# A mixer and FFN layer on eight cores: the order of TensorE's steps in a pair, and dependent steps a pair later

## The chip, the cores and the metric

One Trainium2 chip (trn2), eight cores, one launch. Each core computes 128 of the 1024 tokens (2 sequences of 512). The metric is the device time of the slowest core, in microseconds; lower is better.

## The reference

One layer of a Mamba-2 kind of mixer with a residual and a layernorm, then a gated FFN with a residual and a layernorm, cut to what matters:

```python
proj = einsum('bsd,ed->bse', x, in_proj_w)      # gate 8192 | hBC 8192 + 2*1024 | dt 128
hBC = silu(causal_conv4(hBC) + conv_b)          # hs (128 heads x 64), B and C (8 groups x 128)
dt = clip(softplus(dt + dt_bias), 0, 100);  A_cum = cumsum(dt * -exp(A_log)) in chunks of 128
Y_diag = (C . B) * exp(segsum(A dt)) @ (hs * dt)             # inside a chunk
Y_off  = C @ state of the chunks before * exp(A_cum)
y = Y_diag + Y_off + hs * D;   g = y * silu(gate)
out = (g * rsqrt(mean(g*g per group) + eps) * norm_w) @ out_proj_w.T
x = layernorm(x + out)
# W = base + mean|w - base| * sign(w - base), for w1, w2, w3 (512 x 1792)
x = layernorm(x + (silu(x @ W1.T) * (x @ W3.T)) @ W2.T)
```

## The kernel before

**Tiling.** A core's own 128 tokens are the last chunk of a window of S = 512 tokens (OWN is the start of it). The mixer runs over 72 units m: the 8 groups' B and C (m < G = 8), then 64 pairs j = m - 8 of heads. Eight pairs make a group (PPG), four a quad (QP). Matrix products with weights are done in three split matmuls (`mm3`, L61): each fp32 operand is a high part (ScalarE copies it to float32r) and a low part (GpSimd subtracts), and L63, L64, L65 are the three products.

**A pair.** `project(m)` (L813): 12 split matmuls into `ps_proj[m % 2]`; the causal convolution is ScalarE's `tap3` (L320, line 323) and DVE's three taps (`conv_taps`, L490); ScalarE's `silu` (L326, line 328) ends it. `to_tokens(m)` (L846, line 857) transposes the result into the one bank `ps_tok`; DVE's `by_token(j)` (L531) scales it into `x_tok`, and L537 makes `skip`. `pair(j)` (L876) multiplies: six matmuls for the state (L888) and four inside the chunk (L892). `gate_slice(m)` (L834) computes a quarter of the gate of a quad with the second half of the same weight tile. `project_out(j - OUT_LAG)` (L909) is the output projection of an earlier pair.

**A quad.** When its four pairs are multiplied, ScalarE copies the state (`state_copy`, L356), TensorE multiplies it by C (`from_state`, L896), DVE reads both banks (`add_skip` L547, `add_off` L553), GpSimd adds and multiplies by the gate (`gated`, L755: y at L758, g at L764), ScalarE squares g (`square`, L368), TensorE transposes g (`transpose_gated`, L902, line 906), and ScalarE and DVE split it (`gT_split_hi` L372, line 377; `gT_split_lo` L558, line 561). `from_state` and `transpose_gated` use the one bank `ps_misc`.

**A group.** ScalarE computes the decay factors of the next group's scores in the last pair of a group (`exp_scores`, L344: Relu, then Exp, with a load of Exp's table, and another table load ahead of the next Silu at L328); DVE prepares them (`diffs`, L517, at j % 8 = 2 and 6) and multiplies by C.B in two halves (`weigh_scores`, L525, at j % 8 = 0 and 4). `mean_square` (L566), `rsqrt` (L766) and `out_add` (L574) finish a group's output.

**The order.** Every engine has one queue, written out by hand in a loop over m, and the engines wait for one another by semaphores. What stands first in a step runs first. The weights of unit m+2 are split in step m: ScalarE's `split_hi(m + 2)` (L309, line 315) and GpSimd's `split_lo(m + 2)` (L745, line 747); `project` waits for the low part (`w_lo_done`). In the first step of a group (and at m = 7) `silu` stands ahead of `split_hi`, in the others behind it. The split of the output weights goes by `wo_units(j)` (L215; L354 on ScalarE, L752 on GpSimd), two pairs ahead of their use by OUT_LAG. `f_difference` (DVE, L586) and `distance` (ScalarE, L384 and L386) prepare the FFN's weights in 48 of the pairs (`F_STEPS`: all but j % 8 = 6). SP issues all loads in order: w_raw (three buffers), f_raw (two), wo_raw (four), and at the end four early FFN loads (L298), the last output weights (L301) and the FFN's bases.

Of the kernel before, what the change touches and what calls it, by code (L numbers as in the profile page):

```python
# [27 lines left out]
H, HD, G = 128, 64, 8  # L28
INTER = H * HD
PAIRS = INTER // P  # L30
PPG = PAIRS // G
QP = 4
QUADS = PAIRS // QP
# [16 lines left out]
UNITS = G + PAIRS  # L50
TILE = 2 * HID
PV = TAPS + 2
OUT_LAG = 8
F_STEPS = [j for j in range(1, PAIRS) if j % PPG != PPG - 2][:3 * FU]
WO_LEAD = 2
EARLY = 2 * KD
# [59 lines left out]
def build_mixer(nc, ctx, sh, xT, x_own, valid, w_tiles, w_dt, dt_par, d_row, pair_par, bc_par, w_out, w_ffn, cum_dram):  # L116
# [191 lines left out]
    def _(act):  # L308
# [11 lines left out]
        def tap3(m):  # L320
            act.wait_ge(pe_proj, m + 1)
            p = tap_params(m)
            nc.scalar.activation(conv[m % 2][:, :], ps_proj[m % 2][:, :], ACT.Identity, scale=p[:, 3:4],  # L323
                                 bias=p[:, 4:5]).then_inc(tap3_done, 1)
# [31 lines left out]
        def state_copy(q):  # L356
            act.wait_ge(pe_pair, QP * (q + 1))
            if q >= 1:
                act.wait_ge(pe_off, q)
            nc.scalar.activation(state[:, :], ps_state[:, :], ACT.Copy).then_inc(state_done, 1)  # L360
# [77 lines left out]
        for m in range(UNITS):  # L438
            j = m - G

            silu_first = m == G - 1 or (j > 0 and j % PPG == 0)
            if silu_first:
                silu(m)
            if m + 2 < UNITS:
                split_hi(m + 2)
            if not silu_first:
                silu(m)
            if m < G:
                c_silu(m)
            if j >= QP and j % QP == 0:  # L450
                state_copy(j // QP - 1)
            if j >= QP and j % QP == QP - 1:
                gT_split_hi(j // QP - 1)
            if m == G:
                act.wait_ge(ld_par, 16)
            if m + 1 < UNITS:
                tap3(m + 1)
            if m + 1 < G:
                c_tap3(m + 1)
            if m < G:  # L460
                b_copy(m)
            if m == G - 2:
                first_exps()
            if j >= 0 and j % PPG == PPG - 1 and j // PPG + 1 < G:
                exp_scores(j // PPG + 1)
            for jo in wo_units(j):
                wo_split_hi(jo)
            if j >= QP and j % QP == 2:
                square(j // QP - 1)
            if j >= 1 and f_unit(j - 1) is not None:  # L470
                distance(f_unit(j - 1))
            if j >= 0 and j % QP == QP - 2:
                gate(j // QP)

        for j in range(WO_REST, PAIRS - QP):
            wo_split_hi(j)
        state_copy(QUADS - 1)
        for j in range(PAIRS - QP, WO_DVE):
            wo_split_hi(j)
        square(QUADS - 1)  # L480
# [6 lines left out]
    def _(dve):  # L487
# [163 lines left out]
        for m in range(UNITS):  # L651
            j = m - G
            if m == 1:
                steps()
            if m == 3:
                cum_tables()
            if 4 <= m <= 5:
                diffs(0, m - 4)
            if m == G - 1:
                scale_rows()  # L660
            if j >= QP and j % QP == 0:
                add_skip(j // QP - 1)
            if m == G:
                scale_table()
            if j >= 0:
                if j % PPG in (0, PPG // 2):
                    weigh_scores(j // PPG, j % PPG // (PPG // 2))
                if j == 0:
                    dve.wait_ge(ld_d, 16)
                    dve.wait_ge(dt_done, 1)  # L670
                by_token(j)
            if m + 1 < UNITS:
                conv_taps(m + 1)
            if m + 1 < G:
                c_taps(m + 1)
            if m < G:
                cb_masked(m)
            if j >= QP and j % QP == 0:
                dve.wait_ge(ecum_done, 1)
                add_off(j // QP - 1)  # L680
            if j >= QP and j % QP == 3:
                gT_split_lo(j // QP - 1)
            if 0 <= j < PAIRS - PPG and j % PPG in (2, PPG - 2):
                diffs(j // PPG + 1, j % PPG // (PPG - 2))
            if j >= 0 and f_unit(j) is not None:
                f_difference(f_unit(j))
            if j >= PPG and j % PPG == 3:
                mean_square(j // PPG - 1)
            if j >= OUT_LAG + PPG - 1 and (j - OUT_LAG) % PPG == PPG - 1:
                out_add((j - OUT_LAG) // PPG)  # L690
            if j == F_STEPS[-1] + 2:
                dve.wait_ge(f_abs, 3 * FU)
                nc.vector.tensor_reduce(dist3[:, :].unsqueeze(2), dist[:, :].rearrange("p (w n) -> p w n", w=3), AX_X,
                                        ALU.add).then_inc(dist_sum, 1)
# [9 lines left out]
        dve.wait_ge(y_done, QUADS)  # L704
        dve.wait_ge(sg_done, QUADS)
        nc.vector.tensor_tensor(g[q % 2][:, :], y[:, :], sg[q % 2][:, :], ALU.mult).then_inc(g_done, 1)
        dve.wait_ge(coeff_done, 1)

        def early_weights(units):
# [34 lines left out]
    def _(pool):  # L744
# [45 lines left out]
        for m in range(UNITS):  # L790
            j = m - G
            if m + 2 < UNITS:
                split_lo(m + 2)
            for jo in wo_units(j):
                wo_split_lo(jo)
            if j >= QP and j % QP == 1:
                gated(j // QP - 1)
            if m == G + 1:
                pool.wait_ge(cb_done, G)
                nc.gpsimd.memset(mask[:, :], 1.0).then_inc(ones_set, 1)  # L800
            if j >= PPG and j % PPG == 4:
                rsqrt(j // PPG - 1)
        for j in range(WO_REST, WO_DVE):
            wo_split_lo(j)
# [7 lines left out]
    def _(pe):  # L812
# [116 lines left out]
        for m in range(UNITS):  # L929
            j = m - G  # L930
            if m + 1 < UNITS:
                project(m + 1)
            else:

                pe.wait_ge(dist_sum, 1)
                pe.wait_ge(ones_set, 1)
                pe.wait_ge(conv_done, UNITS - 1)
                nc.tensor.matmul(ps_proj[UNITS % 2][:, 0:3], mask[:, :], dist3[:, :], start=True, stop=True).then_inc(dist_pe, 1)
            if m + 1 < G:
                project_c(m + 1)  # L940
            to_tokens(m)
            if m < G:
                c_dot_b(m)
            if m == 2:
                cum_tables()
            if m == G - 1:
                scale_table()
            if G <= m + 1 < UNITS:
                gate_slice(m + 1)
            if j >= QP and j % QP == 0:  # L950
                from_state(j // QP - 1)
            if j >= QP and j % QP == 2:
                transpose_gated(j // QP - 1)
            if j >= OUT_LAG:
                project_out(j - OUT_LAG)
            if j >= 0:
                pair(j)

        from_state(QUADS - 1)
        for j in range(PAIRS - OUT_LAG, PAIRS - QP):  # L960
            project_out(j)
# [291 lines left out]
```

## Time and profile before

| | us |
|---|---|
| median of 3 runs | 587.88 |
| lowest, highest | 585.81, 602.03 |
| profiled execution | 587.66 |
| its span on the slowest core (0) | 585.9 |
| spans of the eight cores | 579.0 to 585.9 |
| granted TensorE clock of the cores, mean | 0.937 to 0.944 |

The times are of the slowest core. The profile is of one execution on core 0, and its times run from the first instruction. The mixer's pair loop lies between 82 and 491 us, the FFN between 518 and 586. PE is TensorE's matmul queue, PEld its weight loads, DVE VectorE, ACT ScalarE, POOL GpSimd, SP SyncE. A granted clock of 1.00 is 2.4 GHz, 0.50 is 1.2 GHz.

### The profile page before, as it was taken

The numbers are of one execution on the slowest core, as the hardware profiler recorded it, in microseconds if no ns is written. First come the engines' busy times: TensorE is split into PE (matmuls) and PEld (weight loads), VectorE is DVE, ScalarE is ACT, GpSimd is POOL, SyncE is SP. The second block draws the span as 40 slices with busy tenths as digits, with TensorE's granted clock in tenths as the row PEclk, the third lists the DMA queues.
The fourth block names the chain that finished last, engine by engine and source line by source line (L and its number), as shares of the span: only waits on it lengthen the run. The fifth ranks groups of instructions, "written<-read, shape, count | busy, mean of one in ns | idle before, by whom it ended". The sixth has DMA issues, their size and how long they took to land. (4 is left out here: it accounts for less than half of the span.)

```text
span 585.9 us, 7652 instructions; the slowest of 8 cores (579.0 to 585.9 us)
## 1 busy us (share of the span) xinstructions
PE 494.0 (84%) x2551; PEld 401.2 (68%) x2551; DVE 449.3 (77%) x688; ACT 394.6 (67%) x686; POOL 352.2 (60%) x216
## 2 busy tenths in 40 slices
PE   2859698989998999899899989989998997357626
PEld 1648577768786878688687868768786886245524
DVE  2398659977968797798769788876977577699994
ACT  3836855596778768786966887696879644434441
POOL 1434254639774765778487658738774865457661
PEclk9988989999998999999899999998999999759758
DMA  8327443556646665675576557665652515534510
GB/s 213 116 75 249 144 141 100 199 192 190 194 164 224 193 205 177 213 246 172 194 198 205 206 180 215 200 239 166 201 197 75 167 55 153 171 125 134 181 63 18
DMA packets 35926, 98.91 MB, mean 169 GB/s; under 512 B 3760, under 2 KB 10288, under 8 KB 34864
## 3 DMA queue, kind: packets, MB, share of 16 engines
q1 hardware_dynamic: 35888, 98.43, 52.7%
q8 instruction: 21, 0.34, 0.2%
q14 instruction: 17, 0.14, 0.1%
HBM read 98.08 MB, written 0.33 MB: 168 GB/s over the span
## 5 line engine op out<-in xcount | busy, mean ns | idle before, releaser
L747 POOL TENSOR_TENSOR w_lo<-w_raw,w_hi 128x1024 fp32r<-128x1024 f32 x72 | 176.8, 2455 | 143.5 <-ACT w_hi L315 143.5
L490 DVE SCALAR_TENSOR_TENSOR conv<-bank,par,conv 128x511 f32<-128x511 f32 (+2 forms) x192 | 143.1, 745 | 14.2 <-ACT conv L323 9.7
L63 PE MATMUL bank<-x_hi,w_hi 128*128 128x512 f32 (+1 forms) x324 | 131.0, 404 | 11.9 <-DVE x_lo L594 10.6
L65 PE MATMUL bank<-x_hi,w_lo 128*128 128x512 f32 (+1 forms) x324 | 125.2, 386 | 0.0
L64 PE MATMUL bank<-x_lo,w_hi 128*128 128x512 f32 (+1 forms) x324 | 124.3, 384 | 0.0
L752 POOL TENSOR_TENSOR wo_lo<-wo_raw,wo_hi 128x512 fp32r<-128x512 f32 x62 | 84.3, 1366 | 51.0 <-ACT wo_hi L354 51.0
L531 DVE TENSOR_TENSOR x_tok<-bank,w_tab 128x512 f32<-128x512 f32 x64 | 44.1, 689 | 79.6 <-PE bank L857 79.5
L323 ACT ACTIVATE conv<-bank,par 128x512 f32<-128x512 f32 x64 | 49.8, 778 | 63.2 <-PE bank L65 63.2
L63 PEld LDWEIGHTS bank<-x_hi,w_hi 128*128 128x128 f32 x324 | 62.3, 192 | 23.3 <-issue 6.9
L328 ACT ACTIVATE conv<-conv 128x512 f32<-128x512 f32 x72 | 45.2, 628 | 48.4 <-DVE conv L490 48.3
L315 ACT ACTIVATE w_hi<-w_raw 128x1024 fp32r<-128x1024 f32 x72 | 75.5, 1049 | 3.2 <-PE bank L65 2.5
L65 PEld LDWEIGHTS bank<-x_hi,w_lo 128*128 128x128 f32 x324 | 61.8, 191 | 12.9
L857 PE MATMUL bank<-ident,conv 128*128 128x128 f32 x280 | 44.2, 280 | 30.5 <-ACT conv L328 23.8
L64 PEld LDWEIGHTS bank<-x_lo,w_hi 128*128 128x128 f32 x324 | 62.2, 192 | 10.2
L888 PEld LDWEIGHTS bank<-x_tok,b_tok 128*128 128x128 f32 x384 | 52.2, 194 | 18.4 <-DVE x_tok L531 14.4
L857 PEld LDWEIGHTS bank<-ident,conv 128*128 128x128 f32 x280 | 34.2, 143 | 41.6 <-ACT conv L328 34.2
L586 DVE TENSOR_TENSOR f_raw<-f_raw 128x448 f32<-128x448 f32 x48 | 60.7, 1265 | 0.0
L888 PE MATMUL bank<-x_tok,b_tok 128*128 128x128 f32 x384 | 55.9, 282 | 5.2 <-DVE x_tok L531 4.1
L1051 POOL TENSOR_TENSOR w_lo<-f_w,w_hi 128x448 fp32r<-128x448 f32 x24 | 34.0, 1430 | 20.8 <-ACT w_hi L1063 20.8
L63 PE MATMUL bank<-w_hi,x_hi 128*128 128x512 f32 (+1 forms) x88 | 42.3, 481 | 3.5 <-POOL w_lo L1051 2.0
L354 ACT ACTIVATE wo_hi<-wo_raw 128x512 fp32r<-128x512 f32 x64 | 38.8, 624 | 8.2 <-DMA wo_raw<-in_w_out 6.3
L63 PE MATMUL bank<-wo_hi,gT_hi 128*128 128x512 f32 x64 | 35.2, 550 | 8.1 <-DVE gT_lo L561 8.1
(153 smaller groups left out, 906.7 us busy)
## 6 DMA issues: line engine op xcount, KB each, us to landing
w_raw<-in_w_tiles SPq DMA_DIRECT2D x72, 512.0 KB, 5.5
f_raw<-in_w_ffn SPq DMA_DIRECT2D x48, 448.0 KB, 4.6
wo_raw<-in_w_out SPq DMA_DIRECT2D x64, 256.0 KB, 4.6
scores<-cum_rows SPq DMA_DIRECT2D x8, 1024.0 KB, 6.1
x_tok<-in_w_ffn SPq DMA_DIRECT2D x4, 896.0 KB, 4.8
b_tok<-in_w_ffn SPq DMA_DIRECT2D x3, 896.0 KB, 4.8
f_base<-in_w_ffn SPq DMA_DIRECT2D x3, 896.0 KB, 4.8
w_raw<-in_w_ffn SPq DMA_DIRECT2D x3, 448.0 KB, 7.7
```

The source lines that it names most:

```text
L63: nc.tensor.matmul(dst, st_hi, mv_hi, start=first, stop=False)
L64: nc.tensor.matmul(dst, st_hi, mv_lo, start=False, stop=False)
L65: return nc.tensor.matmul(dst, st_lo, mv_hi, start=False, stop=last)
L315: nc.scalar.activation(w_hi[m % SPLIT][:, :], w_raw[m % RAW][:, :], ACT.Copy).then_inc(w_hi_done, 1)
L323: nc.scalar.activation(conv[m % 2][:, :], ps_proj[m % 2][:, :], ACT.Identity, scale=p[:, 3:4], bias=p[:, 4:5]).then_inc(tap3_done, 1)
L328: nc.scalar.activation(conv[m % 2][:, :], conv[m % 2][:, :], ACT.Silu).then_inc(hs_done, 1)
L490: return nc.vector.scalar_tensor_tensor(out=acc, in0=src[:, lo - d:lo - d + n], scalar=par, in1=acc, op0=ALU.mult, op1=ALU.add)
L586: nc.vector.tensor_tensor(f_raw[f % 2][:, 0, :], f_raw[f % 2][:, 0, :], f_raw[f % 2][:, 1, :], ALU.subtract).then_inc(f_diff, 1)
L747: nc.gpsimd.tensor_tensor(w_lo[m % SPLIT][:, :], w_raw[m % RAW][:, :], w_hi[m % SPLIT][:, :].bitcast(F32), ALU.subtract).then_inc(w_lo_don ...
L752: nc.gpsimd.tensor_tensor(wo_lo[j % WO][:, :], wo_raw[j % WO][:, :], wo_hi[j % WO][:, :].bitcast(F32), ALU.subtract).then_inc(wo_lo_done, 1)
L857: last = nc.tensor.transpose(ps_tok[:, c * P:(c + 1) * P], conv[m % 2][:, c * P:(c + 1) * P], ident[:, :])
L888: nc.tensor.matmul(ps_state[:, i * P:(i + 1) * P], b_tok[:, gi, c, :], xt[:, i, c, :], start=c == 0, stop=c == PRIOR - 1)
```

## The change

On TensorE the order in a step is now: projection of unit m+1, its gate slice, output projection, the products of pair j-1 (not j), `from_state` (one step later, j % 4 = 1), `transpose_gated` (one step later, j % 4 = 3), and `to_tokens(m)` last. OUT_LAG goes from 8 to 9. What depends on it moves: on ScalarE `state_copy` behind `tap3`, `square` to j % 4 = 3, `gT_split_hi` to the head of the next quad's first step; on DVE `add_off` to j % 4 = 1 and ahead of the taps, `mean_square` to j % 8 = 4, `out_add` to j % 8 = 0; on GpSimd `gated` to j % 4 = 2 and `rsqrt` to j % 8 = 5. Pair 63's products, `gT_split_hi(14)` and `out_add(6)` go behind the loop. WO_REST, worked out from `wo_units`, goes from 57 to 56.

```diff
-OUT_LAG = 8
+OUT_LAG = 9
...
@@ ScalarE
+            if j >= 2 * QP and j % QP == 0:
+                gT_split_hi(j // QP - 2)
             if silu_first:
                 silu(m)
             if m + 2 < UNITS:
...
-            if j >= QP and j % QP == 0:
-                state_copy(j // QP - 1)
-            if j >= QP and j % QP == QP - 1:
-                gT_split_hi(j // QP - 1)
             if m == G:
                 act.wait_ge(ld_par, 16)
             if m + 1 < UNITS:
                 tap3(m + 1)
+            if j >= QP and j % QP == 0:
+                state_copy(j // QP - 1)
...
-            if j >= QP and j % QP == 2:
+            if j >= QP and j % QP == 3:
                 square(j // QP - 1)
...
+        gT_split_hi(QUADS - 2)
+        state_copy(QUADS - 1)
         for j in range(WO_REST, PAIRS - QP):
             wo_split_hi(j)
-        state_copy(QUADS - 1)
@@ VectorE
             if j >= QP and j % QP == 0:
                 add_skip(j // QP - 1)
+            if j >= OUT_LAG + PPG - 1 and (j - OUT_LAG) % PPG == PPG - 1:
+                out_add((j - OUT_LAG) // PPG)
...
                 by_token(j)
+            if j >= QP and j % QP == 1:
+                dve.wait_ge(ecum_done, 1)
+                add_off(j // QP - 1)
             if m + 1 < UNITS:
                 conv_taps(m + 1)
...
-            if j >= QP and j % QP == 0:
-                dve.wait_ge(ecum_done, 1)
-                add_off(j // QP - 1)
...
-            if j >= PPG and j % PPG == 3:
+            if j >= PPG and j % PPG == 4:
                 mean_square(j // PPG - 1)
-            if j >= OUT_LAG + PPG - 1 and (j - OUT_LAG) % PPG == PPG - 1:
-                out_add((j - OUT_LAG) // PPG)
...
         nc.vector.tensor_tensor(g[q % 2][:, :], y[:, :], sg[q % 2][:, :], ALU.mult).then_inc(g_done, 1)
+        out_add(G - 2)
@@ GpSimd
-            if j >= QP and j % QP == 1:
+            if j >= QP and j % QP == 2:
                 gated(j // QP - 1)
...
-            if j >= PPG and j % PPG == 4:
+            if j >= PPG and j % PPG == 5:
                 rsqrt(j // PPG - 1)
@@ TensorE, behind project(m + 1) and project_c(m + 1)
+            if G <= m + 1 < UNITS:
+                gate_slice(m + 1)
+            if j >= OUT_LAG:
+                project_out(j - OUT_LAG)
+            if j >= 1:
+                pair(j - 1)
+            if j >= QP and j % QP == 1:
+                from_state(j // QP - 1)
+            if j >= QP and j % QP == 3:
+                transpose_gated(j // QP - 1)
             to_tokens(m)
             if m < G:
                 c_dot_b(m)
...
-            if G <= m + 1 < UNITS:
-                gate_slice(m + 1)
-            if j >= QP and j % QP == 0:
-                from_state(j // QP - 1)
-            if j >= QP and j % QP == 2:
-                transpose_gated(j // QP - 1)
-            if j >= OUT_LAG:
-                project_out(j - OUT_LAG)
-            if j >= 0:
-                pair(j)
-
+
+        pair(PAIRS - 1)
         from_state(QUADS - 1)
```

## Rows read from the trace of the kernel before

**Rows 1.** the page, busy us, share of the span and instructions of each engine
```profile
PE 494.0 (84%) x2551; PEld 401.2 (68%) x2551; DVE 449.3 (77%) x688; ACT 394.6 (67%) x686; POOL 352.2 (60%) x216
```

**Rows 2.** waits of TensorE, 100 to 480 us: in total, times, longest
```profile
PE bank L857 <- ACT conv L328: 15.6, 7, 2.8
```

**Rows 3.** TensorE in time (start, duration): products of pairs 0, 8, 56
```profile
82.34 0.94 PE L888 MATMUL bank<-x_tok,b_tok 128*128 128x128 f32 x6 [0.19 <-DVE x_tok L531]
...
133.99 0.83 PE L888 MATMUL bank<-x_tok,b_tok 128*128 128x128 f32 x6
...
450.55 0.83 PE L888 MATMUL bank<-x_tok,b_tok 128*128 128x128 f32 x6
```

**Rows 4.** TensorE in time: one step, and a step with `from_state`
```profile
262.42 1.02 PE L900 MATMUL bank<-state,cT 128*128 128x512 f32 x2
...
263.51 0.39 PE L64 MATMUL bank<-wo_lo,gT_hi 128*128 128x512 f32 x1
...
299.78 0.48 PE L63 MATMUL bank<-x_hi,w_hi 128*128 128x512 f32 x1
...
302.63 0.60 PE L857 MATMUL bank<-ident,conv 128*128 128x128 f32 x4
...
302.99 0.48 PE L63 MATMUL bank<-w_hi,x_hi 128*128 128x512 f32 x1
...
303.78 0.60 PE L906 MATMUL bank<-ident,g 128*128 128x128 f32 x4
...
304.13 0.48 PE L63 MATMUL bank<-wo_hi,gT_hi 128*128 128x512 f32 x1
...
304.92 0.83 PE L888 MATMUL bank<-x_tok,b_tok 128*128 128x128 f32 x6
...
305.95 0.48 PE L63 MATMUL bank<-x_hi,w_hi 128*128 128x512 f32 x1
```

**Rows 5.** TensorE in time: `to_tokens` at a group boundary
```profile
288.31 0.66 PE L857 MATMUL bank<-ident,conv 128*128 128x128 f32 x4 [2.14 <-ACT conv L328]
```

**Rows 6.** DVE in time: a blocked difference, then `by_token`, skip (left out), taps
```profile
253.82 2.83 DVE L586 TENSOR_TENSOR f_raw<-f_raw 128x448 f32<-128x448 f32 x1
...
274.77 0.69 DVE L531 TENSOR_TENSOR x_tok<-bank,w_tab 128x512 f32<-128x512 f32 x1 [1.75 <-PE bank L857]
...
275.57 2.31 DVE L490 SCALAR_TENSOR_TENSOR conv<-bank,par,conv 128x511 f32<-128x511 f32 x3
```

**Rows 7.** ScalarE in time: square, `gT_hi`, `tap3` before the exponentials, a late output load
```profile
275.53 0.62 ACT L370 ACTIVATE junk<-g 128x512 f32<-128x512 f32 x1
...
279.12 1.13 ACT L377 ACTIVATE gT_hi<-bank,par 128x128 fp32r<-128x128 f32 x4
...
280.50 0.78 ACT L323 ACTIVATE conv<-bank,par 128x512 f32<-128x512 f32 x1 [0.25 <-PE bank L65]
...
501.03 0.63 ACT L354 ACTIVATE wo_hi<-wo_raw 128x512 fp32r<-128x512 f32 x1 [6.26 <-DMA wo_raw<-in_w_out]
```

**Rows 8.** GpSimd in time: low splits of the input and output weights, g
```profile
253.67 2.50 POOL L747 TENSOR_TENSOR w_lo<-w_raw,w_hi 128x1024 fp32r<-128x1024 f32 x1 [1.01 <-ACT w_hi L315]
...
270.00 1.28 POOL L752 TENSOR_TENSOR wo_lo<-wo_raw,wo_hi 128x512 fp32r<-128x512 f32 x1 [2.21 <-ACT wo_hi L354]
...
272.61 1.56 POOL L764 TENSOR_TENSOR g<-y,sg 128x512 f32<-128x512 f32 x1
...
289.28 2.36 POOL L747 TENSOR_TENSOR w_lo<-w_raw,w_hi 128x1024 fp32r<-128x1024 f32 x1 [8.01 <-ACT w_hi L315]
```

**Rows 9.** windows behind a boundary: busy per engine, granted clock, DMA share, GB/s
```profile
290.00:292.00 2.00, 2.00 (x4) 0.87 (x4) 1.54 (x3) 2.00 (x6) 2.00 (x2) 0.50 0.16 66
...
292.00:294.00 2.00, 2.00 (x13) 1.81 (x11) 2.00 (x3) 1.89 (x3) 2.00 (x2) 0.68 0.22 25
```

**Rows 10.** TensorE in time: products of pairs 62 and 63
```profile
486.57 0.83 PE L888 MATMUL bank<-x_tok,b_tok 128*128 128x128 f32 x6
...
490.20 0.94 PE L888 MATMUL bank<-x_tok,b_tok 128*128 128x128 f32 x6
```

## The prediction

> **What bounds the kernel now.** I read the page's busy times first: TensorE is busy for 84% of the span, more than any other engine [rows 1]. Then the waits of TensorE between 100 and 480 us: one kind is large, `to_tokens` (L857) waiting for ScalarE's `silu`, 15.6 us in 7 waits [rows 2]. Then the starts of the pair products. Pairs 8 and 56 start at 133.99 and 450.55, so six groups of eight pairs take 316.56 us, 52.76 each [rows 3]. Most of a pair is TensorE at work: from the projection at 299.78 to the next at 305.95 it has no idle time [rows 4]. The seven waits are one per group, 2.14 us long [rows 5], in the pair behind the exponentials. So there are some 16 us of TensorE idle time to win in the loop, and the question is whether the new order wins them.
>
> **TensorE's own work in the new order.** From rows 4: projection 2.85 (299.78 to 302.63), `to_tokens` 0.36, gate 0.79, the four gated transposes 0.35, output projection 0.79, pair products 1.03; sum 6.17. Three split matmuls inside the projection take 2.85/4 = 0.71; the gate and the output take 0.08 more, each being first behind an unsplit operation. In the new order projection, gate and output stand together, so 0.16 goes: a plain step is 6.17 - 0.35 - 0.16 = 5.66. A `from_state` costs 263.51 - 262.42 = 1.09 less the 0.24 of the output matmul inside it, 0.85 [rows 4]. A group (8 pairs, 2 quads) is 8 x 5.66 + 2 x 0.85 + 2 x 0.35 = 47.7 us of work. Nothing else that is issued changes in number; semaphore increments and DMAs are the same, only the one output load (unit 60) goes behind the four early FFN loads on SP's queue at the end.
>
> **The covers.** With the transposes last, `by_token` starts 0.28 into the next step (DVE waits for the end of the last transpose: 302.63 + 0.60 = 303.23, where the next matmul started at 302.99), then `by_token` and skip take 0.80 and three taps 2.31 (274.77 to 275.57, and 2.31) [rows 6]: the convolution is ready 3.4 us into a step, `silu` (0.6) at 4.0, and TensorE wants it at 2.85 + 0.71 + 0.71 + 1.03 = 5.3. So in a plain step `to_tokens` doesn't wait, and the pair products, a step behind, wait for nothing: the waits for `by_token` go. The smaller moves I cost at nothing. `state_copy` and `add_skip` of a quad now wait for the pair products of the same step, 5.3 us into it, instead of the step before; `from_state` and the next quad's first products want them at 5.66 + 4.3, so 4 us cover them. Queued behind `state_copy` on ScalarE are the output split, `distance` and the next `split_hi`, about 1 us later than before; what is left of that cover is counted below. `out_add`, `mean_square` and `rsqrt` have a whole step each. If these covers were gone, each would cost its own 0.6 to 0.7 per quad.
>
> **The group boundary, the largest term.** Let S be the start of the step j = 8g-1. In it ScalarE runs `silu`, then `tap3`, then `exp_scores`, and new behind these `square`; in step 8g it has, new ahead of `silu`, `gT_split_hi`, and only then `silu` and `split_hi(m+2)`. `tap3` now stands behind a `silu` that waits for the taps, so it starts at S + 3.95. Before, the way from `tap3` (280.50) to the start of the low split on GpSimd that follows `split_hi` (289.28) is 8.78 [rows 7, 8]. `square` adds 0.61 and `gT_split_hi` 1.05 (rows of 0.62 and 1.13, back to back with their neighbours) [rows 7]. The low split starts at 3.95 + 8.78 + 1.66 = S + 14.4 and takes 2.36 [rows 8]: S + 16.75. It is the split of the weights of pair 8g+2, whose projection is now the very next thing behind `to_tokens(8g)`. Before, gate, `from_state`, output and pair stood between them. TensorE's own work for both steps is 2 x 5.66 + 0.35 = 11.7, so it is idle for 5.05 us in each group, first about 2 us for `silu` and then 3 for the split. It was 2.14. Bounds: 4.15, if `tap3` started 0.9 earlier as it did before, and 6.25, if a DVE operation of 1.2 comes ahead of the split. I take 5.05, since each link has its row.
>
> **GpSimd in the third pair of a quad.** `gated(q)` moves to j%4 = 2. With S2 the start of that step, `add_off` stands ahead of the taps now, so taps end at S2 + 4.0 (0.6 later, an operation of `by_token`'s size), `silu`, `tap3`, `wo_split_hi` end at S2 + 5.85, and GpSimd does the low output split, y and g in 4.17 (270.00 to 272.61 + 1.56) [rows 8]: until S2 + 10.1. Behind that is queued the low split (2.4) of the projection that TensorE wants at S2 + 5.66 + 6.01 = 11.65. It comes at 12.55: a wait of 0.9 in step 8g+4. (In step 8g the boundary hides it.) DVE's `f_difference` can't run while GpSimd works: one that began at 253.82 took 2.83 us and ended 0.48 behind GpSimd's operation of 253.67 to 256.17 [rows 6, 8]. So `distance` on ScalarE comes late in step 8g+3, `split_hi` behind it too, and I add 0.5 in step 8g+5. Bounds for both together: 0 (each split is done in time) to 3.0 (DVE's difference of the scores, 1.2, is let in ahead of the split each time). I take 1.4, nearest to the queue as the rows have it.
> The Trainium skill (SBUF — State Buffer, "SBUF: two separate sides") says that VectorE and GpSimd share one pair of ports under a lock which the first holds for the whole instruction. The trace agrees with its row of 2.83 us. By that rule DVE can also hold GpSimd up, which would take this term from 1.4 towards its upper end and the sum towards 610.
>
> **The clock.** The stall of 2.14 us was followed, from 290 us on, by 2 us at a granted 0.50 (1.2 GHz) and 2 at 0.68, so some 3.3 us at the lower level, worth at most 1.65 [rows 9]. The new idle time is over twice as long, so I expect the drop in every group, part of it inside the second wait: 1.3, bounds 0 (all of it inside the wait) and 1.65.
> The Trainium skill (TensorE: Matmul & The Clock Gate, "HAM oscillation — how this bites in real kernels") puts the cost of a throttled stretch at half of its length, and counts one such stretch per tile in a loop that waits once per tile. By that rule the 1.3 would be 1.65 in each group and the sum 607; the trace agrees as far as rows 9 go.
>
> **Sum.** A group is 47.7 + 5.05 + 1.4 + 1.3 = 55.45, against 52.76: +2.7, and six such groups +16.2. The opening (pairs 0 to 8) took 51.65 [rows 3]; there is no output projection in it, so a step is 4.95: six of them, 0.85 for a `from_state`, 1 for a late DVE, then 16.75 + 1.3 make 49.6, and with the pair products' waits off about -3. The last six steps have the 0.9 again. At the end pair 63 has to wait for its own transposes: from the end of `to_tokens(62)` 3.4 + 0.6 + 0.6 + 0.75 = 5.4 us, where it followed pair 62's end by 2.6 (486.57 + 1.03 to 490.20) [rows 10]: +2.8. Behind it `out_add(6)` now stands ahead of output units 56 to 59 and the last gated transposes, some 3 us more, but ScalarE stands 6.26 us for an output load until 501.03 [rows 7]; that covers it, so 0 (up to +3 if the load comes no later than before and the cover is used up). Sum: -3 + 16.2 + 0.9 + 2.8 = +16.9. The profiled execution took 587.66 (span 585.9, so 1.8 around it), as good as the median 587.88. Forecast 604.8 us.
>
> **Rivals.** (1) Near no change, and below 599.6: the boundary costs its 5.05, but GpSimd's queue and the clock cost nothing: a group is 52.75, no change; 587.7 - 3 + 0 + 2.8 gives 588. For it: the boundary is the only term read from whole rows; against it: both other terms have rows too. (2) Faster: the next split is not what TensorE waits for behind `to_tokens(8g)`. That decides at S + 11.7: only if the low split ended before it would a group be 47.7 + 2.1 + 0.9 = 50.7, 2.1 less than before; 588 - 3 - 12.4 + 0.9 + 2.8 = 576 us. For it: 15.6 us of waits are there to be saved, and pair products no longer wait. Against it: the ScalarE chain alone is longer than 11.7. (3) Slower still: DVE's `weigh_scores` (1.2) starts just ahead of the boundary's split, which then waits for it, and the other two terms are at their upper bounds: a group is 47.7 + 6.25 + 3.0 + 1.65 = 58.6, 5.8 more than before; 35 for six, and 588 - 3 + 35 + 1 + 3 = 624 us. For it: both want it within a few tenths of S + 14.4, and the row of 2.83 us shows what a loser pays [rows 6]. Against it: GpSimd loses only where DVE is first, and `weigh_scores` has other work ahead of it.
>
> **Chances.** The forecast 0.58 (its own range 597 to 611), rival 1 0.26, rival 2 0.06, rival 3 0.10. Range: 586 to 616; beyond it lie rivals 2 and 3 and the tails. About 2% can be told from no change: faster 0.06, within 0.28 (rival 1 and the lower end of the forecast), slower 0.66.
>
> **What would show it.** In the profile after: the pair products (L888) wait for nothing in the loop; `to_tokens` of pairs 8, 16, ... waits some 2 us for `silu`, and the projection behind it 3 us for L747; ScalarE's order there is Relu, Exp, Square, four `gT_hi`, table load, Silu; a shorter wait of the projection for L747 in pairs 12, 20, ...; more time at a granted 0.5; groups of 54 to 57 us. It is wrong if the projection behind `to_tokens(8g)` starts without a wait, or if groups come to 51 us or less.

## The result, and the profile after

| | us |
|---|---|
| before, median of 4 runs | 587.77 |
| after, median of 4 runs (lowest, highest) | 635.64 (635.04, 636.71) |
| after / before, with its 95% interval | 1.083 (1.080 to 1.086) |
| profiled execution after: time, span (core 5) | 635.72, 634.0 |

The change makes the kernel slower by 48 us, where 17 were predicted; the range ended at 616. The span went from 585.9 to 634.0, so 48.1 us are to be found. Lines move by one or two: `split_lo` is L749, `to_tokens` L859, the pair products L890 and L894, `transpose_gated` L908, `diffs` L518, `weigh_scores` L526, `f_difference` L587.

The busy times on the page of the kernel after, beside [rows 1]: TensorE has the same 2551 instructions and is busy 16 us longer, so some of them ran slower; the rest of the 48 us is waiting.
```profile
PE 510.0 (80%) x2551; PEld 418.8 (66%) x2551; DVE 466.8 (74%) x688; ACT 393.4 (62%) x686; POOL 364.5 (57%) x216
```
Waits of TensorE in the kernel after, 134 to 489 us (in total, times, longest). The large wait of [rows 2] has become smaller, and a new one, for GpSimd's low split, is more than twice as large as that was:
```profile
PE bank L63 <- POOL w_lo L749: 41.1, 25, 3.7
PE bank L859 <- ACT conv L328: 8.6, 12, 1.1
```
TensorE around a group boundary in the kernel after, which answers to [rows 4, 5]. S, the start of step 8g-1, is 292.89; the three projections behind it start at 300.47, 311.36 and 320.73:
```profile
292.89 0.48 PE L63 MATMUL bank<-x_hi,w_hi 128*128 128x512 f32 x1
...
300.47 0.50 PE L63 MATMUL bank<-x_hi,w_hi 128*128 128x512 f32 x1 [1.27 <-POOL w_lo L749]
...
307.00 0.66 PE L859 MATMUL bank<-ident,conv 128*128 128x128 f32 x4 [1.08 <-ACT conv L328]
311.36 0.80 PE L63 MATMUL bank<-x_hi,w_hi 128*128 128x512 f32 x1 [3.70 <-POOL w_lo L749]
...
320.73 0.48 PE L63 MATMUL bank<-x_hi,w_hi 128*128 128x512 f32 x1
```
ScalarE in the same stretch, beside [rows 7]. From Relu to the high split (L315) it has no gap:
```profile
296.86 0.76 ACT L323 ACTIVATE conv<-bank,par 128x512 f32<-128x512 f32 x1
298.23 1.91 ACT L346 ACTIVATE scores<-scores 128x2048 f32<-128x2048 f32 x1 [0.61 <-DVE scores L518]
300.16 1.28 ACT L348 ACT_TABLE_LOAD   x1
301.45 1.92 ACT L348 ACTIVATE scores<-scores 128x2048 f32<-128x2048 f32 x1
303.28 0.61 ACT L370 ACTIVATE junk<-g 128x512 f32<-128x512 f32 x1
...
303.89 1.12 ACT L377 ACTIVATE gT_hi<-bank,par 128x128 fp32r<-128x128 f32 x4
305.02 1.28 ACT L328 ACT_TABLE_LOAD   x1
306.32 0.63 ACT L328 ACTIVATE conv<-conv 128x512 f32<-128x512 f32 x1
306.86 1.04 ACT L315 ACTIVATE w_hi<-w_raw 128x1024 fp32r<-128x1024 f32 x1
```
GpSimd and DVE there, beside [rows 6, 8]:
```profile
295.82 1.29 POOL L766 TENSOR_TENSOR g<-y,sg 128x512 f32<-128x512 f32 x1
297.07 3.34 POOL L749 TENSOR_TENSOR w_lo<-w_raw,w_hi 128x1024 fp32r<-128x1024 f32 x1
307.97 3.33 POOL L749 TENSOR_TENSOR w_lo<-w_raw,w_hi 128x1024 fp32r<-128x1024 f32 x1 [7.56 <-ACT w_hi L315]
```
```profile
296.20 2.00 DVE L518 TENSOR_TENSOR scores<-scores,cum_t 128x1024 f32<-128x1024 f32 x1
...
307.87 1.22 DVE L526 TENSOR_TENSOR scores<-scores,cb 128x1024 f32<-128x1024 f32 x1
```
Read together: `diffs` begins at 296.20 while GpSimd has g until 297.11, and ends 1.1 behind that, at 298.20; the split that begins at 297.07 ends at 300.41, which is 2.2 behind the end of `diffs`. At 307.97 the split begins 0.10 behind `weigh_scores` and takes 3.33 instead of 2.36. In the kernel before, `diffs` took 1.22 all 12 times; after, it takes 1.96 to 2.02 all 12 times.

Windows of the kernel after behind the boundary (columns as in [rows 9]): the clock is at its lower level from the end of the new wait on, for longer than in [rows 9].
```profile
308.00:310.00 2.00, 0.00 (x0) 0.00 (x0) 2.00 (x4) 2.00 (x5) 2.00 (x1) 1.00 0.83 311
...
312.00:314.00 2.00, 2.00 (x6) 1.61 (x5) 1.03 (x2) 0.69 (x2) 2.00 (x2) 0.50 0.80 179
314.00:316.00 2.00, 2.00 (x6) 1.53 (x5) 0.00 (x0) 0.00 (x0) 2.00 (x2) 0.50 0.88 273
316.00:318.00 2.00, 2.00 (x7) 1.55 (x7) 0.00 (x0) 1.11 (x2) 0.51 (x1) 0.64 0.88 128
```
The drop is more frequent too. In the kernel before, the same wait of 2.14 us was followed by it at three of the six boundaries of core 0 (step 8g+8, defined next, takes 10.8 to 10.9 us there and 9.3 at the other three). In the kernel after it comes at all six, and the step behind it takes 8.1 to 9.4 us.

The measure of all that follows is the step: from the start of one projection to the next, mean of the six groups between pairs 8 and 56, on the core profiled (0 before, 5 after; the eight cores agree within 0.3 a group). Step 8g+7 and step 8g+8 are the two of the boundary (292.89 to 311.36 above).

| step | 8g+1 | +2 | +3 | +4 | +5 | +6 | +7 | +8 | group |
|---|---|---|---|---|---|---|---|---|---|
| before | 5.71 | 6.17 | 6.10 | 7.12 | 5.71 | 6.16 | 5.72 | 10.06 | 52.76 |
| after | 8.65 | 5.62 | 7.58 | 6.08 | 7.13 | 5.63 | 7.58 | 10.89 | 59.16 |

**Where the 48.1 us are.** The start of step 9 comes 1.1 earlier than before (133.91 for 135.03); the six groups take 38.4 more; the last six steps, to the matmul with `dist3`, 3.4 more (39.5 for 36.05); from there to the FFN's first transposes of `outacc` 7.3 more (37.73 for 30.40). Of these 7.3, 4.3 lie ahead of pair 63's products (6.86 behind the `dist3` matmul, where it was 2.57) and 3.0 behind them.

The experiments ran on two chips on which some cores stood at a lower granted clock in most runs, for the kernel before too (medians 598.6 to 600.1 us there), so beside each median stands the span of the undisturbed cores (median over cores and runs), which for the kernel before is 583 on these chips, and for the kernel after 632.7 in its own runs, and the steps given are those of one such core.

### The profile page after: what moved, and what is told of

Its sections match the earlier page's. It is cut to its first block and busy times, and to the rows that moved or that the text cites. A ratio compares the mean times of both kernels' runs of the same rounds, so it can differ in the third digit from the quotient of the medians.

```text
span 634.0 us, 7652 instructions; the slowest of 8 cores (631.9 to 634.0 us)
## 1 busy us (share of the span) xinstructions
PE 510.0 (80%) x2551; PEld 418.8 (66%) x2551; DVE 466.8 (74%) x688; ACT 393.4 (62%) x686; POOL 364.5 (57%) x216
## 5 line engine op out<-in xcount | busy, mean ns | idle before, releaser
L749 POOL TENSOR_TENSOR w_lo<-w_raw,w_hi 128x1024 fp32r<-128x1024 f32 x72 | 190.5, 2646 | 150.3 <-ACT w_hi L315 150.3
L63 PE MATMUL bank<-x_hi,w_hi 128*128 128x512 f32 (+1 forms) x324 | 139.0, 429 | 52.7 <-POOL w_lo L749 43.6
L65 PE MATMUL bank<-x_hi,w_lo 128*128 128x512 f32 (+1 forms) x324 | 130.8, 404 | 0.0
L64 PE MATMUL bank<-x_lo,w_hi 128*128 128x512 f32 (+1 forms) x324 | 130.7, 403 | 0.0
L63 PEld LDWEIGHTS bank<-x_hi,w_hi 128*128 128x128 f32 x324 | 66.0, 204 | 71.9 <-POOL w_lo L749 51.2
L315 ACT ACTIVATE w_hi<-w_raw 128x1024 fp32r<-128x1024 f32 x72 | 75.7, 1051 | 0.7 <-DMA w_raw<-in_w_tiles 0.7
L65 PEld LDWEIGHTS bank<-x_hi,w_lo 128*128 128x128 f32 x324 | 65.7, 203 | 14.3
L64 PEld LDWEIGHTS bank<-x_lo,w_hi 128*128 128x128 f32 x324 | 66.5, 205 | 11.1
L859 PE MATMUL bank<-ident,conv 128*128 128x128 f32 x280 | 45.3, 285 | 27.5 <-ACT conv L328 20.8
L587 DVE TENSOR_TENSOR f_raw<-f_raw 128x448 f32<-128x448 f32 x48 | 62.7, 1306 | 0.0
L859 PEld LDWEIGHTS bank<-ident,conv 128*128 128x128 f32 x280 | 33.3, 150 | 39.6 <-ACT conv L328 35.1
L890 PEld LDWEIGHTS bank<-x_tok,b_tok 128*128 128x128 f32 x384 | 53.1, 193 | 6.3 <-DVE x_tok L532 1.5
L890 PE MATMUL bank<-x_tok,b_tok 128*128 128x128 f32 x384 | 54.0, 277 | 0.8 <-DVE x_tok L532 0.8
L63 PE MATMUL bank<-w_hi,x_hi 128*128 128x512 f32 (+1 forms) x88 | 36.9, 420 | 3.5 <-POOL w_lo L1054 2.0
L1066 ACT ACTIVATE w_hi<-f_w 128x448 fp32r<-128x448 f32 x36 | 20.5, 576 | 26.2 <-DVE f_w L1045 25.9
```

The source lines that it names most:

```text
L63: nc.tensor.matmul(dst, st_hi, mv_hi, start=first, stop=False)
L64: nc.tensor.matmul(dst, st_hi, mv_lo, start=False, stop=False)
L65: return nc.tensor.matmul(dst, st_lo, mv_hi, start=False, stop=last)
L315: nc.scalar.activation(w_hi[m % SPLIT][:, :], w_raw[m % RAW][:, :], ACT.Copy).then_inc(w_hi_done, 1)
L587: nc.vector.tensor_tensor(f_raw[f % 2][:, 0, :], f_raw[f % 2][:, 0, :], f_raw[f % 2][:, 1, :], ALU.subtract).then_inc(f_diff, 1)
L749: nc.gpsimd.tensor_tensor(w_lo[m % SPLIT][:, :], w_raw[m % RAW][:, :], w_hi[m % SPLIT][:, :].bitcast(F32), ALU.subtract).then_inc(w_lo_don ...
```

## The experiments

Theory: the boundary's chain on ScalarE and GpSimd, now straight ahead of the next projection, is the main cost, and the clock and GpSimd's queue add to it. Rivals: waits in the queue of one engine stand for another's, so that moving one link changes nothing; or the lower clock is only a sign of the wait and costs nothing by itself.

**a2: the high split of pair 8g+2 ahead of the exponentials.**
```diff
-            if m + 2 < UNITS:
+            if m + 2 < UNITS and not (j > 0 and j % PPG == 0):
                 split_hi(m + 2)
...
             if j >= 0 and j % PPG == PPG - 1 and j // PPG + 1 < G:
+                split_hi(m + 3)
                 exp_scores(j // PPG + 1)
```


> Changed kernel, but ScalarE's high split of the weights of pair 8g+2 stands ahead of the exponentials, right behind tap3. Theory (the boundary is set by the chain through the exponentials to that split): TensorE's wait of 3.7 us for the low split goes, silu comes 1.0 us later, so its wait grows from 1.1 to 1 to 2 us; step 8g+8 falls from 10.9 to 8 to 9 us and the low clock of step 8g+1 shrinks: a group of 55 to 56.5 us, and a span of 606 to 616 us where the changed kernel has 634. Rival (silu is what the boundary waits for): the wait for silu takes the place of the other, 628 us or more.


Measured: 605.18 us median, span 594.0. Step 8g+8 goes from 10.89 to 7.17, step 8g+1 from 8.65 to 6.95 (6.53 in five of six groups), a group to 53.77. TensorE at the boundary in a2: only the wait of 1.1 to 1.3 us for `silu` is left behind the exponentials, and in five of the six groups no lower clock follows it.
```profile
285.34 0.50 PE L63 MATMUL bank<-x_hi,w_hi 128*128 128x512 f32 x1 [1.28 <-POOL w_lo L750]
...
292.10 0.66 PE L860 MATMUL bank<-ident,conv 128*128 128x128 f32 x4 [1.27 <-ACT conv L328]
292.51 0.48 PE L63 MATMUL bank<-x_hi,w_hi 128*128 128x512 f32 x1
```
Better than expected, since the clock came back with the wait. (In the first group, where the wait for `silu` is 4.94 us, the lower clock is still there.) One position in ScalarE's queue is worth about 39 us (632.7 to 594.0), where the change cost 48.

**w1: the clock by itself.** Fourteen matmuls whose result isn't used run ahead of the wait for the split, in the same bank as the projection that starts it anew; they add work and take none away.
```diff
+            if m > 2 * G and (m - G) % PPG == 2:
+                for _ in range(14):
+                    nc.tensor.matmul(ps_proj[m % 2][:, :], x_hi[:, 0, OWN:S], x_hi[:, 0, :], start=True, stop=True)
             pe.wait_ge(w_lo_done, m + 1)
```


> Changed kernel with 14 matmuls of no use ahead of the wait for the low split in the projection of pair 8g+2 (their result is overwritten). Theory (some 2.2 us of each group are TensorE's lower clock behind the wait): the granted clock stays at 1.00 behind the boundary, a group falls from 59.2 to 57 us, the time to 619 to 625 us. Rival (the lower clock costs little, since the next steps wait for other engines anyway): 633 us or more.


Measured: 622.74 us median, span 618.8. Only step 8g+1 changes, 8.65 to 6.54. TensorE in w1, the useless matmuls first; they leave 0.55 of the wait:
```profile
304.22 3.45 PE L821 MATMUL bank<-x_hi 128*128 128x512 f32 x14
...
308.22 0.50 PE L63 MATMUL bank<-x_hi,w_hi 128*128 128x512 f32 x1 [0.55 <-POOL w_lo L749]
```
As expected. The clock costs 2.1 us a group on average (8.65 - 6.54), 12.7 in the six groups, on top of the wait; the last six steps, which begin with a boundary's clock, get 2.8 back as well.

**b1: `to_tokens(8g)` back ahead of gate, output and pair.** The diff moves it right behind the projection where j % 8 = 0; nothing else.


> Changed kernel, but in the first step of each group TensorE transposes right behind the projection, as in the kernel before, and gate, output projection and products follow it. Theory (ScalarE's and GpSimd's chain sets the start of the next projection, whatever TensorE does ahead of it): the wait for silu grows from 1.1 to some 3.5 us, the wait for the low split shrinks from 3.7 to some 1.3, and the time stays within 5 us of 636. Rival (transposes last is what costs the time at the boundary): 2 to 3 us less in each of 7 groups, 616 to 622 us.


Measured: 648.71 us median, span 626.3; groups 58.45. Waits of TensorE on core 0 in b1, 134 to 485 us:
```profile
PE bank L859 <- ACT conv L328: 27.1, 17, 3.5
PE bank L63 <- POOL w_lo L749: 17.1, 20, 1.3
```
The wait is renamed, from the split to `silu`, and stays. The span is 6.4 below the kernel after's, a little more than the 5 that were expected to be the most, and far from the rival's 14 to 20. So TensorE's order at the boundary is at most a small part of the cause (a group falls by 0.3 to 0.7); the chain behind the exponentials is nearly as long for both.

**a1: `silu` and the high split first in a group's first step,** `gT_split_hi` and `square` of the group's second quad behind them.
```diff
-            if j >= 2 * QP and j % QP == 0:
+            if j >= 2 * QP and j % PPG == QP:
                 gT_split_hi(j // QP - 2)
...
             if not silu_first:
                 silu(m)
+            if j >= PPG and j % PPG == 0:
+                gT_split_hi(j // QP - 2)
+                square(j // QP - 2)
...
-            if j >= QP and j % QP == 3:
+            if j >= QP and j % QP == 3 and (j % PPG != PPG - 1 or j == PAIRS - 1):
                 square(j // QP - 1)
```


> Changed kernel, but at the start of a group ScalarE runs silu and the high split of the weights first, and the high part of the gated transposes and the square behind them. Theory (ScalarE's chain to GpSimd's low split sets when the projection of pair 8g+2 starts, 18.5 us behind the start of step 8g-1): the chain is 1.7 us shorter, and GpSimd's split no longer runs beside DVE's weighing of the scores (3.3 us to 2.4), so 16 to 17 us, and the time falls from 636 to 618 to 626 us. Rival (the reordering on TensorE itself costs the time): 633 us or more.


Measured: 616.22 us median, span 607.7. Step 8g+8 falls by 2.62, to 8.27, and step 8g+1 by 0.70, somewhat more than expected. The two operations that the change put into the chain cost 1.66 by their rows; the other 1.0 is that the split now runs ahead of `weigh_scores` and keeps its length (2.35, not 3.33). GpSimd at the boundary in a1:
```profile
297.35 2.35 POOL L752 TENSOR_TENSOR w_lo<-w_raw,w_hi 128x1024 fp32r<-128x1024 f32 x1 [5.92 <-ACT w_hi L315]
```

**a3: y and g ahead of the low output split on GpSimd** (`gated` ahead of the `wo_split_lo` loop).


> Changed kernel, but in the third pair of a quad GpSimd does y and g ahead of the low split of the output weights. Theory (GpSimd's queue makes the projection of step 8g+4 wait 1.24 us in each group, and in step 8g the same wait is hidden by the group boundary): the wait of 1.24 goes in 7 groups, the group boundary is as long as before: 626 to 630 us. Rival (the wait is one for ScalarE's high split, or is given back at the next wait): 634 us or more.


Measured: 630.06 us median, span 623.1. Step 8g+3 falls from 7.58 to 6.06, but 8g+4 rises from 6.08 to 7.42: most of the gain is given back one step later, where ScalarE's high split stands behind `distance`, which waits for DVE's `f_difference`, which waits for GpSimd.

**d1: a3, with `distance` behind the next step's high split,** and `gT_split_hi` behind the split in the fifth pair.
```diff
-            if j >= 1 and f_unit(j - 1) is not None:
-                distance(f_unit(j - 1))
...
             if m + 2 < UNITS:
                 split_hi(m + 2)
+            if j >= 2 * QP and j % PPG == QP:
+                gT_split_hi(j // QP - 2)
+            if j >= 2 and f_unit(j - 2) is not None:
+                distance(f_unit(j - 2))
```


> As a3 (GpSimd does y and g first), and ScalarE's distance (Abs, Sign of the FFN's weights) stands behind the high split of the next step, as does the high part of the gated transposes in the fifth pair of a group. Theory (a3's gain of 1.5 us in step 8g+3 was given back in step 8g+4, because ScalarE's split stands behind distance, which waits for DVE's f_difference, which GpSimd holds up): step 8g+4 falls from 7.4 to at most 5.9 us, 8g+5 from 6.8 to 6.6, a group from 58.4 to 56.5 or less, span 610 to 615 us. Rival (the split is late for another reason): step 8g+4 stays above 7 us, span 620 or more.


Measured: 629.49 us median, span 618.8. The steps 8g+3, +4, +5 and +7 are 6.06, 5.62, 6.53 and 6.06: the queue's term is gone. But step 8g+8 is 13.40, and the span missed the 610 to 615 expected. DVE of the boundary in d1 (core 2): with GpSimd's split right ahead, `diffs` takes 2.97, and Relu waits 1.58 for it.
```profile
289.00 2.97 DVE L520 TENSOR_TENSOR scores<-scores,cum_t 128x1024 f32<-128x1024 f32 x1
```
The chain is counted from S. Steps 8g+7 and 8g+8 together take 19.46, where they took 18.47 in the kernel after: 1.0 more, as `diffs` does. So what step 8g+7 gains (the wait of 1.27 for its projection's low split is gone), step 8g+8 waits out.

**t1: the end.** The last gated transposes ahead of output units 56 to 59, and `square` and `gT_split_hi` of the last quad ahead of ScalarE's last output splits.


> Changed kernel, but behind the loop TensorE transposes g of the last quad ahead of output units 56 to 59, and ScalarE's square and gT_split_hi of it stand ahead of its last output splits. Theory (the end is longer by the wait for out_add(6) and the transposes behind units 56 to 59): from the FFN's first transposes back to pair 63 2 to 4 us less, span 630 to 632 us, groups as in the changed kernel. Rival (the loads of the output weights set the end): 634 us.


Measured: 642.30 us median, span 629.9; from `dist3` to the FFN 34.95 instead of 37.73, so 2.8 us, as expected; the groups stay at 59.10.

**c2: a1, a2, a3, d1 and t1 together.**


> All the edits together: a1, a2, a3, d1 and t1 (not b1, not w1). Theory (with the splits of the weights ahead of whatever waits, TensorE's new order is free of waits): a group of 49 to 51 us against 52.8 of the kernel before, no more than 1 us of waits in it, span 565 to 580 us, 1 to 3.5% faster than the kernel before. Rival (DVE and GpSimd can't follow TensorE at this pace, whatever the order): 53 us a group or more, span 588 or more.


Measured: 596.14 us median, span 580.3, groups 52.63: missed, the group came out no shorter than before. Step 8g+8 is down to 6.63, but step 8g+1 took 9.28; in it TensorE waits 0.6 for GpSimd's output split, 0.7 for `by_token` and 0.8 for `silu`. DVE in c2 behind the boundary (core 2):
```profile
285.55 1.13 DVE L566 SCALAR_TENSOR_TENSOR gT_lo<-bank,par,gT_hi 128x128 fp32r<-128x128 f32 x4 [4.25 <-ACT gT_hi L377]
...
287.12 0.68 DVE L552 TENSOR_TENSOR y_diag<-bank,skip 128x512 f32<-128x512 f32 x1
...
290.17 0.68 DVE L536 TENSOR_TENSOR x_tok<-bank,w_tab 128x512 f32<-128x512 f32 x1
```
With `gT_hi` now behind `silu`, DVE stands 4.25 us in its own queue for it, and all of the next pair is behind it.

**c3, c4, c5: who holds c2.** c3 puts DVE's `gT_split_lo` of the group's second quad behind the next step's taps, and ScalarE's `gT_split_hi` and `square` of it behind `tap3`, `state_copy` and the output split. c4 is c2 without a1's order; c5 is c4 with only DVE's move.
```diff
-            if j >= QP and j % QP == 3:
+            if j >= QP and j % QP == 3 and (j % PPG == QP - 1 or j == PAIRS - 1):
                 gT_split_lo(j // QP - 1)
+            if j >= PPG and j % PPG == 0:
+                gT_split_lo(j // QP - 2)
```


> The five moves together, with VectorE's gT_split_lo of a group's second quad moved behind the taps of the next step, and ScalarE's gT_split_hi and square of it behind tap3, state_copy and the output split. If what was left in the combination was VectorE standing 4.25 us in its queue for gT_hi, the wait of the projection in step 8g+1 goes: that step comes from 9.28 to 6.6-7.2 us, a group from 52.63 to 50-51, and the span of the undisturbed cores to 15 us under the combination's (564 to 572). Rival: what holds step 8g+1 is ScalarE's own queue behind the exponentials; then the step stays over 8.5 and the group within 0.7 of 52.6.

> The combination without a1 (gT_split_hi and square of the quad stay at their places of the kernel after), so a2, a3, d1 and the end's move. The rows of a2 and d1 alone add to a group of 49.7 (6.95, 5.64, 6.06, 5.62, 6.54, 5.63, 6.06, 7.17 + 0.5). If the reordering by a1 is what cost the combination its gain, the group is 49.7 to 51 and step 8g+1 under 7.5. If the boundary's chain runs through VectorE whatever ScalarE's order, the group stays at 52 to 53 and one of the steps 8g+8 and 8g+1 is over 9.

> As c4, with VectorE's gT_split_lo of a group's second quad behind the taps of the next step. If VectorE's wait for gT_hi in its queue is a cost in c4, this one is faster by 1 us a group or more; if gT_hi at the head of ScalarE's step is early enough, within 0.3 of it.


Measured: c3 590.53 us median (lowest 578.05), span 570.0, group 51.73, step 8g+1 8.38. c4 609.96, span 587.8, group 53.43. c5 603.95, span 588.0, group 53.77. c4 misses both forms of its expectation, the second narrowly: step 8g+8 is 9.69, with a wait of 3.6 for `silu`. `square` and `gT_hi` stand ahead of `silu` as in a2; on top of that Relu waits 0.66 for `diffs`, and step 8g+7 is 1.5 shorter. DVE's move alone gives nothing (c5, a group no shorter than in c4); ScalarE's order is needed first. c3's span lies in its range, but the step 8g+1 came down by 0.9 on core 0, where 2.1 to 2.7 were expected. Windows of core 0 in c3 behind two waits of 2.0 us for `silu`, and TensorE at the output projection in two of the steps 8g+1:
```profile
178.00:180.00 2.00, 2.00 (x11) 1.66 (x10) 1.79 (x5) 2.00 (x6) 0.76 (x1) 1.00 0.83 242
...
284.00:286.00 2.00, 2.00 (x6) 1.52 (x5) 1.93 (x5) 2.00 (x7) 2.00 (x2) 0.50 1.00 414
286.00:288.00 2.00, 2.00 (x9) 1.62 (x9) 1.18 (x4) 2.00 (x6) 1.42 (x2) 0.97 0.29 115
```
```profile
182.48 0.47 PE L63 MATMUL bank<-wo_hi,gT_hi 128*128 128x512 f32 x1 [0.84 <-POOL wo_lo L760]
...
234.11 0.47 PE L63 MATMUL bank<-wo_hi,gT_hi 128*128 128x512 f32 x1 [2.16 <-issue]
```
Three things hold the step. Behind the 1.98 us that `to_tokens` waited for `silu` at 282, the clock is at its lower level; behind the 2.00 us at 178 it isn't. Over the eight cores it drops at 17 of the 48 boundaries (six on each core). Where it doesn't drop, TensorE waits 0.85 for GpSimd's output split and the step takes 7.63; where it does, the slower matmuls cover that wait, and the step takes 7.7 to 8.2 (once 9.0). And in one step of core 0 (and one of core 7) there is a single gap of 2.16, which the profile puts down to no engine and whose cause is open; that step takes 10.60 and lifts the mean of the six to 8.38. On cores 1 to 4 the mean is 7.65 and a group 51.1 to 51.2.

**c6: c3 with eight useless matmuls ahead of `to_tokens(8g)`'s wait for `silu`** (as in w1, in `ps_tok`).


> c3 with eight useless matmuls (0.23 us each, 1.8 us) issued ahead of the wait for silu in the steps 8g. If the 1.8 us of step 8g+1 above 6.5 are the lower clock behind that wait of 2.0 us, the step comes from 8.4 to 6.5-6.8, a group from 51.7 to 49.8-50.2 and the span of an undisturbed core from 567-573 to 557-564, with step 8g+8 within 0.3 of 7.65. If something else holds the step, it stays over 8 and the span within 3 us of c3's.


Measured: 590.03 us median (before, beside it: 600.1), span 568.7, group 51.05. Step 8g+1 is 7.64, which is the 7.63 of the boundaries of c3 without a drop, and not the 6.5 to 6.8 expected. Waits of TensorE on core 0 in c6, 130 to 440 us:
```profile
PE bank L63 <- POOL wo_lo L760: 5.1, 6, 0.9
PE bank L63 <- DVE gT_lo L566: 0.9, 1, 0.9
```
The wait for GpSimd's output split stands in every group. So keeping the clock up gives back some 0.5 us, and only where it had dropped (8.14 to 7.64); the rest of the 1.8 us above 6.5 is that wait, not the clock. Of the 0.74 between the means of core 0, 0.5 is the one gap of c3, so the two spans, 570.0 and 568.7, are the fairer comparison.

c3 is faster than both kernels: 590.53 against 598.6 for the kernel before on the same chip, and 570.0 against 583 on undisturbed cores. Its ratio has no interval here.

## Why the prediction was wrong

**Right.** TensorE's own work: steps 8g+2 and 8g+6 are 5.62 and 5.63 for 5.66 predicted. The waits for `by_token` are gone inside the groups. The main term and its mechanism: the split of pair 8g+2 comes late behind ScalarE's chain; `tap3` started at S + 3.97 (3.95 predicted), the ScalarE order is the one given, and a2 removes the term by one move.

**Wrong in size, six groups: 59.16 where 55.45 was summed.** Three terms were too small.
- *The boundary*, 16.75 from S to the end of the split; measured 311.30, so S + 18.41. (The split ahead of it ends at 300.41 and makes TensorE wait 1.27, which the sum left out; d1 shows that this wait costs nothing by itself.) Two links were taken at their undisturbed length: Relu waits 0.61 for `diffs`, which g on GpSimd blocks, because `gated` was moved a step later; and `weigh_scores` begins 0.10 ahead of the split, which then takes 0.97 more. The second is the mechanism that rival 3 had at 0.10; it was named as the upper bound and then not taken, "since each link has its row". The rows were of links that stood alone. For both boundary steps together this is 1.7 us a group (18.47 where 16.75 was summed).
- *GpSimd in the third pair*, 1.4; measured (7.58 - 6.01) + (6.08 - 5.66) + (7.13 - 6.51) = 2.6 in steps 8g+3 to 8g+5. The place was right: a3 and d1 together remove it. The size was off by 1.2, as DVE's `diffs` stands in this step too and holds up the split: in each of the six groups it takes 3.34 and not 2.4, and everything queued behind it comes later. This is what the upper bound of 3.0 named (DVE's difference of the scores let in ahead of the split). Of the 48 records of the split between 134 and 489 us 18 are over 3.0 us, none was before; six are these, the other twelve the two of each boundary. DVE, GpSimd and TensorE in the kernel after:
```profile
269.82 1.97 DVE L518 TENSOR_TENSOR scores<-scores,cum_t 128x1024 f32<-128x1024 f32 x1
...
270.66 3.34 POOL L749 TENSOR_TENSOR w_lo<-w_raw,w_hi 128x1024 fp32r<-128x1024 f32 x1
...
274.05 0.50 PE L63 MATMUL bank<-x_hi,w_hi 128*128 128x512 f32 x1 [1.24 <-POOL w_lo L749]
```
- *The clock*, 1.3 with 1.65 as its upper bound; measured 2.1 by w1, 1.5 to 2.8 by boundary. The bound came from the stretch behind a wait of 2.14 us; behind waits of 1.08 and 3.70 the stretch is longer, 6 to 13 matmuls of the projection behind the same two waits.

These are 1.7, 1.2 and 0.8: 3.7 a group, 22 us in six. The Trainium skill (SBUF — State Buffer, "SBUF: two separate sides") says that whichever of the two starts first holds the shared ports for its whole instruction. The trace agrees within 0.2 us: g's end at 297.11 and the 1.22 of an undisturbed `diffs` give 298.33 (measured 298.20), and that and the 2.36 of an undisturbed split give 300.56 (measured 300.41). The prediction used it only to lean towards an upper bound, not to put the operations of both engines on one line in time. The Trainium skill (TensorE: Matmul & The Clock Gate, "HAM oscillation — how this bites in real kernels") puts the cost at half of the throttled stretch: at this boundary matmuls are 0.43 apart and not 0.23 from 311.36 to some 317.3, and the step takes 9.37 for 6.54, 2.8 for about 6 us, so the trace agrees about as well. What failed was the length.

**Wrong at both ends, 9 us.** The opening gained 1.1, not 3: its own boundary has the same 1.7 more. The last six steps cost 3.4, not 0.9: they begin with a boundary's clock (2.8 of it, by w1), which the term left out. Pair 63 cost 4.3, not 2.8. TensorE in time in the kernel after, beside [rows 10]:
```profile
532.50 1.12 PE L908 MATMUL bank<-ident,g 128*128 128x128 f32 x4 [1.83 <-POOL g L766]
533.40 1.06 PE L859 MATMUL bank<-ident,conv 128*128 128x128 f32 x4
535.25 1.65 PE L890 MATMUL bank<-x_tok,b_tok 128*128 128x128 f32 x6 [0.78 <-DVE x_tok L532]
```
`to_tokens(63)` stands behind the gated transposes, which wait for g. And behind pair 63 the cover of the output load's wait didn't hold: 3.0, the upper end of what was given (0 to 3), and t1 gets 2.8 of it back. The whole: 16.9 + 22.2 + 1.9 + 2.5 + 1.5 + 3.0 = 48.0.

**The bounds.** The three were independent terms in the sum, and their upper bounds together stood only in rival 3. The first two are not independent: both grow because `gated`, moved a step later, now stands on GpSimd beside `diffs` on DVE, in step 8g+3 as in step 8g+7. The sum of the upper bounds was 58.6 a group, and even that was passed, by the boundary (6.8 for 6.25) and the clock (2.1 for 1.65).

## What to carry to other kernels

When steps move on several engines at once, lay the new queues beside each other in time around the longest chain, and for engines that exclude each other add the other's remaining time to every link that touches one; rows of undisturbed operations are lower bounds. What a reorder of the busiest engine takes away as waits can come back as a late weight split whose high part stands behind a long operation in another queue: look for the work that can go ahead of that operation, since one such move was worth 39 us here, where the whole change had cost 48. And price each wait twice, once for itself and once for the clock behind it, less what a slower stretch hides of the next wait.

## What was unexpected of the hardware

Waits of 1.3 us left the clock at its full level in five groups of a2. Waits of about 2 us were followed by matmuls 0.43 apart at some boundaries and not at others: at three of six on core 0 of the kernel before (2.14 us), at 17 of 48 over the cores of c3 (2.0 to 2.6 us, but for two of 0.4 without a drop). Useless matmuls in the wait kept them 0.23 apart (w1). `diffs` on DVE takes 1.22 alone and 2.00 or 2.97 beside GpSimd, always ending 1.1 behind GpSimd's operation, while the operations with an input from PSUM (`by_token`, 0.69) kept their time. The load of an activation table is 1.28 us between two operations that follow each other with nothing else added: Relu ends at 300.14 and Exp starts at 301.45.
